# First attention: the sums of exponentials taken from the value product, and a new order of the steps

### Which function is being tuned?

```python
def _layernorm(x): return (x - mean(x)) / sqrt(var(x) + 1e-5)      # over the 64 channels

def _L0_attn_ref(x, Wq, Wk):          # x: (8, 1101, 64), already normed: its 64 channels sum to zero
    q = x @ Wq.T ; k = x @ Wk.T
    attn = softmax(q @ k.T / 8)       # (8, 1101, 1101)
    return attn @ x                   # the values are x itself

h = _L0_tok_ref(x, ...)               # token mixing, 1024 tokens
h = concatenate([h, txt], axis=1)     # 1101 tokens, 8 batches
h = h + _L0_attn_ref(_layernorm(h), Wq, Wk)
h = h + _L0_ffn_ref(_layernorm(h), ...)   # rope, 4 causal heads, 8 experts of which 2 are weighted in
```

### What does the change do?

The values get a column of ones (`xv` has 65 columns) and the value product uses columns 1 to 64: 63 channels and the ones, so that its last row is the sum of the exponentials. Channel 0 is made when the product is turned back: `fold_a` has a first column of minus ones for the 63 channels, beside the identity. The additions on GpSimd, their waits, the buffer `sums` and the products with ones are gone. The order of the steps is another one, and three sides run further behind.

```diff
-        ones = sb("ones", [P, 1])
+        fold_a = sb("fold_a", [P, C + 1])
-        xv = sb("xv", [P, NT, C])
+        xv = sb("xv", [P, NT, C + 1])
...
+            for h in range(2):
+                hs = slice(C * h, C * h + C)
+                dve.tensor_copy(fold_a[hs, 1:C + 1], ident[hs, hs])
+                dve.tensor_scalar(fold_a[hs, 0:1], ident[hs, C * h + C - 1:C * h + C], -1.0, None, ALU.add)
...
+                    pool.wait_ge(p_dv, 3)
+                    pool.memset(xv[:, :, C:C + 1], 1.0).then_inc(p_slots, 1)
...
             def turn_back(c):
                 k = xr.next()
                 pe.wait_ge(av_copy, upto(av_copy, c + 1))
-                pe.wait_ge(at_added, upto(at_added, added(NT * (c + 1) - 1)))
                 banks.fill(k, av_rows, upto(av_rows, c + 1))
                 for t in range(3):
-                    pe.matmul(PS[:, k, 66 * t:66 * t + C], oT[:, tile(3 * c + t)], fold[:, :], start=True, stop=True)
-                    m = pe.matmul(PS[:, k, 66 * t + C:66 * t + C + 1], sums[:, c % 2, tile(t)], ones[:, :],
+                    m = pe.matmul(PS[:, k, 66 * t:66 * t + C + 1], oT[:, tile(3 * c + t)], fold_a[:, :],
                                   start=True, stop=True)
...
-                            pe.matmul(PS[C * h:C * h + C, XO, 0:WIDTH[c]], xv[0:key, i, :],
+                            pe.matmul(PS[C * h:C * h + C, XO, 0:WIDTH[c]], xv[0:key, i, 1:C + 1],
...
                         act.wait_ge(av_part, upto(av_part, n - 7))
-                        act.wait_ge(at_added, upto(at_added, added(n - 8)))
...
-                if name == "attend":
-                    n, attends = attends, attends + 1
-                    c, jt = n // NT, n % NT
-                    if n < 3 * NT and jt:
...
-                        pool.tensor_tensor(total, ring_a[0:key, (n - 1) % 8, 0:wide] if jt == 1 else total,
-                                           ring_a[0:key, n % 8, 0:wide], ALU.add).then_inc(at_added, 1)
...
         TURNS_OF_A_BATCH = (
-            "u4 v1 w3 x1 u8 v1 u1 v1 u1 w1 v2 u2 v1 w2 x1 u1 w1 u1 w1 x1 v1 x1 u2 y2 u1 y1 u1 x1 u1 x1 w1 u1 "
...
+            "v1 u1 v1 u1 v1 u3 w2 v1 u3 x1 w3 u1 x1 u1 v1 u3 v1 u1 v1 u4 w1 x2 u2 w1 v1 w1 x1 v2 x1 u2 v1 u2 "
...
-        BEHIND = {"x": 0, "u": 37, "y": 77, "v": 79, "w": 66}
+        BEHIND = {"x": 0, "u": 53, "y": 77, "v": 91, "w": 74}
```

More of the change, by code:

```diff
@@ L132, in early_fusion_kernel @@
         oT = first.take(P, TP)
-        sums = first.take(P, 2, CW)
         att = first.take(P, 3, C)
@@ L229, in early_fusion_kernel @@
         at_exp = sem("at_exp", 27)
-        at_added = sem("at_added", 24)
         av_part = sem("av_part", 27)
@@ L355, in early_fusion_kernel @@
         PARTS = [Part(0, 0, 6, (0, 1), (0, 1, 2)), Part(1, 6, 9, (2,), (3, 4))]
-        def added(n):
-            return (NT - 1) * (n // NT) + max(n % NT, 1)
         XO, YO = 2, 7
@@ L516, in first_sets @@
             put(f(xb[:, T_IMG:TP]), 0.0)
-            put(ones[:, :], 1.0)
             put(kp[:], 0.0)
@@ L623, in setup_tensor @@
             pe.wait_ge(p_down, 2)
-            pe.wait_ge(p_slots, 1)
+            pe.wait_ge(p_slots, 2)
             yield "ready"
@@ L678, in setup_vector @@
             yield "down"
-            dve.wait_ge(p_slots, 1)
+            dve.wait_ge(p_slots, 2)
             yield "ready"
@@ L1273, in mix_pool @@
             upto = counts(b)
-            norms = attends = mixes = 0
+            norms = mixes = 0
             for name in names:
@@ L1283, in mix_pool @@
                             .then_inc(gated, 1)
-                if name == "attend":
-                    n, attends = attends, attends + 1
-                    c, jt = n // NT, n % NT
-                    if n < 3 * NT and jt:
[L1289 to L1297, removed]
-                        pool.tensor_tensor(total, ring_a[0:key, (n - 1) % 8, 0:wide] if jt == 1 else total,
-                                           ring_a[0:key, n % 8, 0:wide], ALU.add).then_inc(at_added, 1)
-                        if jt == NT - 1:
-                            pool.wait_ge(at_added, upto(at_added, added(n)))
-                elif name == "norm":
+                if name == "norm":
                     norms += 1
```

### What does the profiler show before the change?

One profiled execution on the slowest core, in us unless ns is written; L12 is line 12 of the kernel. 1 busy time (PEld: TensorE's weight loads), 2 busy tenths in 40 slices (PEclk: granted clock), 3 DMA queues, 4 the chain that ended last, 5 costly groups with the idle time before them and its releaser, 6 DMA issues.

```text
span 1407.2 us, 23482 instructions
## 1 busy us (share of the span) xinstructions
PE 1289.3 (92%) x8155; PEld 931.9 (66%) x8155; DVE 988.6 (70%) x2103; ACT 724.6 (51%) x1456; POOL 802.9 (57%) x816
## 2 busy tenths in 40 slices
PE   4686899899998999999999999999998999989876
PEld 4464667686776757676766867677676866667554
DVE  2444957896769856897759866798577967699253
ACT  3333365554655465553655456554654646652742
POOL 1634345875287653866277652866458652873245
PEclk9888999999999999999999999999999999999999
DMA  6000000320013100230003200131003200121022
GB/s 176 21 1 8 1 1 1 102 68 21 1 40 95 48 9 1 75 91 17 9 10 107 66 9 1 47 107 29 9 2 91 78 22 2 36 90 49 9 94 87
DMA packets 65389, 60.85 MB, mean 43 GB/s; under 512 B 30457, under 2 KB 64185, under 8 KB 65273
## 3 DMA queue, kind: packets, MB, share of 16 engines
q1 hardware_dynamic: 64120, 55.17, 13.6%
q10 hardware_dynamic: 1152, 4.19, 0.8%
HBM read 56.79 MB, written 2.55 MB: 42 GB/s over the span
## 4 chain that ended last, share of the span: by engine, by line
PE 56%; POOL 18%; DVE 9%; issue 8%; ACT 6%; DMA 2%; SPq 1%; POOLq 0%; ACTq 0%; DVEq 0%
PE PS L698 12%; PE PS L699 10%; POOL region L1298 9%; PE PS L1348 6%; PE PS L1489 5%; POOL ring_y L1951 5%; PE PS L1402 5%; PE PS L1386 5%; PE PS L759 4%; PE PS L693 3%; DVE nmp_y L1638 2%; ACT ring_y L1539 2%; POOL st_u L1269 1%; PE PS L839 1%; DMA ring_y<-w_rows 1%
## 5 line engine op out<-in xcount | busy, mean ns | idle before, releaser
L1951 POOL TENSOR_TENSOR ring_y<-ring_y 128x384 f32<-128x384 f32 (+3 forms) x264 | 275.2, 1060 | 143.2 <-DVE ring_y L1840 116.2
L1539 ACT ACTIVATE ring_y<-PS 128x668 f32<-128x668 f32 (+5 forms) x288 | 182.2, 665 | 92.6 <-PE PS L1386 90.7
L1282 POOL TENSOR_TENSOR ring<-ring,gT 128x512 f32<-128x512 f32 x128 | 163.9, 1302 | 88.3 <-ACT ring L914 88.3
L1604 ACT ACTIVATE ring_y<-PS 128x384 f32<-128x384 f32 (+3 forms) x264 | 123.0, 478 | 175.8 <-PE PS L699 167.5
L698 PE MATMUL PS<-fT,w_s 128*128 128x384 f32 (+2 forms) x528 | 186.4, 354 | 0.4 <-DVE nmp_y L1638 0.2
L1638 DVE TENSOR_REDUCE nmp_y<-PS 128x2 f32<-128x736 f32 (+4 forms) x176 | 167.2, 993 | 27.7 <-PE PS L1348 26.1
L1298 POOL TENSOR_TENSOR region<-region,ring 128x384 f32<-128x384 f32 (+2 forms) x168 | 168.0, 1000 | 22.2 <-POOL region L1298 0.9
L699 PE MATMUL PS<-fT,w_s 128*128 128x384 f32 (+2 forms) x528 | 175.7, 334 | 0.0
L1840 DVE TENSOR_TENSOR ring_y<-PS,ring_y 128x384 f32<-128x384 f32 (+3 forms) x264 | 137.4, 533 | 44.9 <-ACT ring_y L1604 41.1
L1348 PE MATMUL PS<-kT,qT 128*128 128x368 f32 (+5 forms) x480 | 140.3, 379 | 4.6 <-DVE region L1065 1.8
L1489 PE MATMUL PS<-ring_y,w_s 128*64 128x384 f32 (+2 forms) x528 | 109.3, 504 | 33.4 <-POOL ring_y L1951 33.4
(11 more groups left out here) (241 smaller groups left out, 2704.8 us busy)
## 6 DMA issues: line engine op xcount, KB each, us to landing
ring_y<-w_rows SPq DMA_DIRECT2D x48, 192.0 KB
ring_y<-w_rows SPq DMA_DIRECT2D x24, 167.0 KB
ring_y<-w_rows SPq DMA_DIRECT2D x16, 189.0 KB
ring_y<-w_rows SPq DMA_DIRECT2D x16, 186.0 KB
ring_y<-w_rows SPq DMA_DIRECT2D x16, 135.0 KB
ring_y<-w_rows SPq DMA_DIRECT2D x16, 132.0 KB
ring_y<-w_rows SPq DMA_DIRECT2D x16, 129.0 KB
qp<-in_L_tok_d_gamma_batched ACTq DMA_DIRECT2D x4, 512.0 KB, 4.3
```

Source lines behind the costliest of these rows:

```text
L1282: pool.tensor_tensor(ring[:, n % 6, :], ring[:, n % 6, :], gT[:, n % NTI, half(n // NTI)], ALU.mult)\
L1539: act.activation(heads_of(u // 2)[0:key, :, p, keep:WIDTH[c]], PS[0:key, k:k + 2, keep:WIDTH[c]], ACT.Exp, scale=HD ** -0.5).then_inc(bx_e ...
L1951: pool.tensor_tensor(hid[0:gw, u % HIDS, 0:wide], ring_y[0:gw, u % 4, 0:wide], hid[0:gw, u % HIDS, 0:wide], ALU.mult)\
```

### How long did it take before?

| | |
|---|---|
| median of 3 runs | 1406.84 us |
| profiled execution: its own time, span | 1409.9 us, 1407.2 us |
| mean granted clock of TensorE | 0.978 of full speed |
| TensorE busy with matmuls | 1289.3 us (92%), 8155 |
| VectorE busy | 988.6 us (70%) |
| GpSimd busy | 802.9 us (57%), 816 |
| of it, sums of exponentials (L1298) | 168.0 us x168 and 24 more of 1.01 us |
| ScalarE busy | 724.6 us (51%) |
| chain that ended last | PE 56%, POOL 18%, DVE 9%, issue 8%, ACT 6% |

### Faster or slower?

Faster: a run takes 0.61% less time than it did.

The change takes 1399.26 us (median of 5 runs, 1397.81 to 1401.04) against 1407.96 us of the kernel before in the same rounds: a ratio of 0.9939, 95% interval 0.9925 to 0.9954, 8.7 us faster. The forecast was 1386 us. On a second chip the ratio was 0.9922 (0.991 to 0.9935).

A forecast was written before the change was run, and what follows sets the result against it. The prediction took TensorE, busy 146.14 of 150 us, as the limit in the steady part. Its terms: 1406.8 - 14.4 (products) - 12 (GpSimd) + 5 (drain) = 1385 us; it forecast 1386 us, range 1368 to 1403.

The forecast's parts named there:

- The work removed from TensorE: At the turning back: 72 products with ones gone at 0.20 us each, 14.4 us saved, all on the limiting engine.
- The freed GpSimd: At the experts' second product: TensorE's wait for GpSimd's multiplication, about 23 us over 8 batches, would halve, saving 12 us.
- The new order: At the kernel's end: sides w, v, u run later, 8.5 us more drain, some 5 us of it idle for TensorE.
- The rival, a slower kernel by the order: Engines wait for each other: two or three us more idle per batch, drain 12 us longer, about 1416 us; slower: chance 0.10.

### Why was the prediction right and wrong?

The change took 8.7 us off 1408 us, a ratio of 0.9939, where 1386 us, 21 us less, were forecast. The direction was right and the time lies in the range, but the gain is less than half of that forecast. The main cause of the outcome: taking the sums of exponentials off GpSimd and the products with ones off TensorE gives 20.5 us when the old order is kept (1390.79 against 1411.3 us, ratio 0.9861), and the new order takes 8.8 us of that back (1399.59 us on the same chip). The forecast was 14.4 us for the products and 12 us for GpSimd, less 5 us for the order. On that chip, done one after the other (first the sums taken off, then the products, then the new order), they measured 10.6 us, 9.9 us and 8.8 us, 11.7 us together: each of the three came out 2 to 4 us worse than forecast. (The 8.7 and the 11.7 us of the two chips are ratios of 0.9939 and 0.9922, whose intervals overlap.)

**The work removed from TensorE, forecast at 14.4 us "on the limiting engine".** The work went: one turning back fell from 1.36 to 0.69 us of TensorE, 24 x 0.67 = 16 us. But it was not worth that by itself. With the products gone and the sums still made on GpSimd, in the old order, the kernel took 1418.51 us against 1410.68: 0.5% slower. TensorE then came sooner to its wait for the experts' multiplications, which stand behind the sums in GpSimd's queue; idle time over six batches rose from 31.4 to 42.7 us, and the clock fell at all six turns in place of four. Only with the sums gone did the products' removal pay, 1401.37 - 1390.79 = 10.6 us, and even then not in full: the wait for the multiplication grew from 1.14 to 1.83 us per batch, 5.5 us over 8 batches, about what is missing from the 16 us. The step that failed is the reading that an engine busy 146 of 150 us is the limit everywhere, so that what is taken off it counts in full: at the turn of a batch the limit was GpSimd, for some microseconds, and a saving on TensorE ahead of it turned into waiting. That GpSimd's queue is strictly in order, as the Trainium skill has it (TensorE: Matmul & The Clock Gate, the table at its head), agrees with the trace of the kernel with the sums and without the products: the multiplications start at 587.24 us, right after the sums end at 587.17 us.

**The freed GpSimd, forecast at 12 us, half of a wait of 23 us.** The size was about right by luck, as the reason was another. With the sums gone and the products kept, in the old order, the kernel took 1401.37 against 1411.3 us: 9.9 us. Of 8.6 us that six steady batches gained in the traces, 2.5 us were idle time of TensorE; 6.1 us were busy time, with the same 6038 matmuls at a granted clock of 1.00 in place of 0.99. Before, TensorE waited 1.9 to 2.6 us for the multiplication behind the sums at four of six turns, and the granted clock of the 10 us around it was 0.66 to 0.86 (at the other two turns it waited 1.91 us and the clock stayed full); without the sums that wait was at most 1.1 us, and the clock did not fall. With the products gone as well, the sums were worth 25.0 us (1418.51 - 1393.52). In the change itself the wait for the multiplication did fall, from 17.3 to 12.5 us in 950 us, but it still takes 1.9 us at every turn, the clock still falls at three of the six, and idle time as a whole stayed, 31.4 and 30.8 us over six batches: other waits of the new order, for the mask on GpSimd and for the norms on VectorE, took its place.

**The terms do not add up.** The forecast added 14.4 and 12 us. The two removals hold each other: alone they were worth -7.8 us (1410.68 to 1418.51) and 9.9 us (1411.3 to 1401.37), together 17.2 and 20.5 us on the two chips. What TensorE would wait for once it had less to do is the question that the prediction left out.

**The new order, forecast at a cost of 5 us in the drain.** It cost 8.8 us on one chip. In the traces 5.4 us of it lie behind the last turning back. That is close to the forecast, but the forecast had TensorE idle there, and its idle time is the same in both orders (31.2 and 31.3 us): 17 more matmuls are left, and the clock is 0.93 in place of 0.95. The further 3.1 us lie in the six steady batches, which the prediction had counted as a part of GpSimd's gain. There the idle time is no larger (30.0 against 31.1 us) and TensorE is busy 929.22 against 925.02 us with the same 5931 matmuls. The granted clock, 0.99 against 1.00, is one part of that; how much is the clock and how much the finer mixing of unlike matmuls (the order changes from one side to the next 236 times per batch in place of 219) stays open. The order is not simply worse, either: with the sums kept it was 30.5 us slower than the old one (1449.03 against 1418.51 us) and with the products kept too 44.9 us (1455.59 against 1410.68 us), and there the turning back comes right behind the last sums and waits some 4 us for them in every batch. It fits the kernel without sums better than the kernel before, but less well than the old order does.

**The rival, a slower kernel by the order.** Its mechanism was real: the order alone made the kernel before 45 us slower, with a wait of some 4 us for the sums in every batch. Without the sums it shrank to 8.8 us, and the gains outweighed it.

### What carries over to other kernels?

An engine that is busy 97% of the time can still be held by another one at a few fixed places per round; find those places first, and ask of a saving whether the engine then only arrives earlier at the same wait. Take two co-limiting pieces of work apart by runs with one of them alone, as their gains do not add up. When a new order comes along with a change, time the change in the old order too: here that was the better kernel by 8.8 us.

### What did the hardware show that was not expected?

Less work on TensorE made the kernel slower: 72 products fewer, 0.5% more time, with the granted clock at 0.66 in the 10 us around a wait of 3.55 us. In the kernel before no wait of its steady part is over 2.64 us, and yet the clock fell at four of six turns, after waits of 1.92 to 2.64 us; at the other two, after 1.91 us, it stayed full. With the sums gone, the products kept and no wait over 1.2 us it stayed full in all six steady batches. With 1.83 us at every turn, in the old order with both removals, and with 1.91 to 1.94 us, in the change, it fell at some turns only. What decides between them was not found.

VectorE and GpSimd's sums slowed each other down. The residual's addition, the same 128x192 elements from two operands in SBUF, by groups of instructions (columns: count, then busy us and mean ns, then idle time before), before; one of them in the timeline of VectorE before; and the group after:

```profile
L1141 DVE TENSOR_TENSOR H<-H,region 128x192 f32<-128x192 f32 x24 | 15.2, 635 | 0.8
```

```profile
739.28 1.10 DVE L1141 TENSOR_TENSOR H<-H,region 128x192 f32<-128x192 f32 x1
```

```profile
L1138 DVE TENSOR_TENSOR H<-H,region 128x192 f32<-128x192 f32 x24 | 8.6, 358 | 0.8
```

It took 635 ns in the mean in the kernel with the sums and 358 ns in the one without; the one at 739.28 us started with a sum on GpSimd that took until 740.2 us, and lasted 1.10 us. The Trainium skill (SBUF — State Buffer, Who interferes with whom) says that a VectorE instruction with two SBUF inputs contends with a GpSimd instruction that reads SBUF; this trace agrees. In these traces the slower one is the one that starts later. At 739.28 us the sum had started 0.02 us earlier (739.26 us), and the addition took 1.10 us. In the kernel without the products but with the sums, in the old order, the addition at the same place started 0.01 us before the sum, at 582.47 us, and took 0.36 us:

```profile
582.46 0.36 DVE L1146 TENSOR_TENSOR H<-H,region 128x192 f32<-128x192 f32 x1
```

There the four sums took 4.70 us in place of 4.29 us, and the multiplication that TensorE waits for stands behind them. How much of the gain of the freed GpSimd came this way was not measured by itself.
